# Ten instead of nine of every 64 edge tiles fetched by matmul in the two GIN passes of a graph network

**Profile.** The page is one execution under the profiler, slowest core; times in us unless marked ns, Lnnn a source line. Parts: engine busy times, 40 slices in busy tenths (PEclk is TensorE's granted clock), DMA queues, the critical chain, the costliest instruction groups (busy, mean ns, idle before and its releaser), DMA issues.

```text
span 10227.7 us, 208348 instructions
## 1 busy us (share of the span) xinstructions
PE 7799.2 (76%) x62828; PEld 6996.3 (68%) x62828; DVE 6894.5 (67%) x16446; ACT 2993.8 (29%) x3702; POOL 7173.9 (70%) x7560
## 2 busy tenths in 40 slices
PE   6877787757888888757766777588888878888886
PEld 5776676645666666546666666577777757777775
DVE  4777777756777777655556656677777757777776
ACT  2222222211111111111111111255555535555553
POOL 5777777744777777647777777577777757777775
PEclk6677767766999999968899888799999979999998
DMA  4333333311222222134444444211111111111111
GB/s 111 79 80 80 79 80 80 80 45 31 46 48 46 48 46 48 34 79 103 104 103 104 105 103 104 60 37 37 37 35 37 37 28 36 36 37 37 35 37 29
DMA packets 1226976, 618.83 MB, mean 61 GB/s; under 512 B 1067169, under 2 KB 1095795, under 8 KB 1226116
## 3 DMA queue, kind: packets, MB, share of 16 engines
q0 software_dynamic: 241248, 352.27, 13.6%
q1 hardware_dynamic: 984996, 257.15, 11.2%
HBM read 587.74 MB, written 24.85 MB: 60 GB/s over the span
## 4 chain that ended last, share of the span: by engine, by line
POOL 62%; issue 23%; PE 7%; DVE 3%; DMA 3%; ACT 1%; DVEq 0%; SPq 0%; ACTq 0%; POOLq 0%
POOL work L667 24%; POOL work L692 24%; POOL work L644 14%; DMA work<-kv_table,src_idx 2%; PE psum L970 1%; PE psum L937 1%; PE psum L991 1%; PE psum L1255 1%; PE psum L944 1%; PE psum L1056 1%; PE psum L914 1%; ACT big L761 1%; DVE psum L1394 0%; DVE big L1396 0%; PE psum L950 0%
## 5 line engine op out<-in xcount | busy, mean ns | idle before, releaser
L692 POOL DMA_INDIRECT work<-kv_table,src_idx x3224 | 3042.2, 944 | 1216.3 <-issue 1005.2
L1368 DVE TENSOR_TENSOR acc<-acc,psum 64x128 f32 (+1 forms) x4040 | 1135.4, 281 | 1067.9 <-PE psum L970 882.1
L644 POOL DMA_INDIRECT work<-xt_table,src_idx x1487 | 1408.5, 947 | 544.6 <-issue 452.9
L1255 PE MATMUL psum<-big 128*128 128x192 bf16 x18918 | 1681.6, 251 | 0.0
L1255 PEld LDWEIGHTS psum<-big 128*128 128x128 bf16 x18918 | 1595.6, 100 | 85.6 <-issue 78.3
L667 POOL DMA_INDIRECT work<-x_table,src_idx x1387 | 1311.6, 946 | 452.5 <-issue 420.5
L667 POOL DMA_INDIRECT work<-y_table,src_idx x1387 | 1317.4, 950 | 430.7 <-issue 422.1
L970 PE MATMUL psum<-onehot,work 128*64 128x128 f32 x6464 | 930.1, 306 | 540.8 <-DMA work<-y_table,src_idx 191.5
L1350 DVE TENSOR_TENSOR onehot<-psum,dst_rel 128x1024 f32<-128x1024 f32 x1010 | 1223.7, 1212 | 106.8 <-issue 68.7
L970 PEld LDWEIGHTS psum<-onehot,work 128*64 128x64 f32 x6464 | 821.1, 155 | 623.0 <-issue 428.7
L1368 DVE TENSOR_TENSOR big<-big,psum 64x128 f32 (+1 forms) x4040 | 1136.5, 281 | 20.2 <-DVE acc L1368 20.2
(11 more groups left out here) (250 smaller groups left out, 9599.3 us busy)
## 6 DMA issues: line engine op xcount, KB each, us to landing
work<-q_table SPq DMA_DIRECT2D x3232, 32.0 KB
work<-kv_table,src_idx POOLq DMA_INDIRECT x3224
edge_in<-in_edge_attr_dram SPq DMA_DIRECT2D x201, 256.0 KB
onehot_t<-code_line SPq DMA_DIRECT2D x50, 576.0 KB
edge_in<-in_edge_attr_dram SPq DMA_DIRECT2D x201, 128.0 KB
work<-xt_table,src_idx POOLq DMA_INDIRECT x1487
work<-x_table,src_idx POOLq DMA_INDIRECT x1387
work<-y_table,src_idx POOLq DMA_INDIRECT x1387
```

The source lines that it names most:

```text
L644: pool.indirect_dma_start(gin_rows[:, g % 4, k, :], None, xt_table, bass.IndirectOffsetOnAxis(src_idx[:, t:t + 1], 0)).then_inc(row_gather ...
L692: pool.indirect_dma_start(gathered_rows(u, width)[:, k, :], None, table, bass.IndirectOffsetOnAxis(src_idx[:, t:t + 1], 0)).then_inc(C["ga ...
L1255: mm = nc.tensor.matmul(dense_ps[:, q // 2, q % 2, :], slot(t, s)[:, q * P:(q + 1) * P], parts_of[:, t, :], start=False, stop=t == BLOCKS ...
L1368: nc.vector.tensor_tensor(to, to, of(k)[0:width, 0:P], ALU.add).then_inc(C["added"], 1)
```

**Timings so far.**

| | us |
|---|---|
| median of 3 runs (lowest to highest) | 10235.62 (10232.75 to 10238.06) |
| the profiled execution, its time | 10229.5 |
| its span | 10227.7 |
| GpSimd (POOL) busy in the span | 7173.9 (70%) |
| TensorE (PE) busy | 7799.2 (76%) |
| VectorE (DVE) busy | 6894.5 (67%) |
| ScalarE (ACT) busy | 2993.8 (29%) |

**Computes.**

```python
def _gin_agg(x, src, dst, num_nodes):
    agg = jax.ops.segment_sum(x[src], dst, num_segments=num_nodes)
    return agg + x
x = _gin_agg(x, src, dst, n) @ W1 + b1
x = jax.nn.relu(x)
x = _gin_agg(x, src, dst, n) @ W2 + b2
```

**Change tried.** Ten tiles of a span are multiplied out: the group with r = 7 and two tiles of the next group. The one-hots, the block numbers and the distances are 1280 columns wide instead of 1152, and the block numbers lie in five rows of 256 (258 apart) instead of nine of 128 (130 apart). Four of the ring's 14 slots lie in the layer output at the head of `big`, and VectorE and ScalarE wait for the store that reads it before they fill the ring; two slots in `edge_in` and `window` are given up. Pass 2 keeps its five tiles.

```diff
-WIDE = 9
+WIDE = 10
+LINES = 5
...
-        chosen = big[:, at_ring:at_ring + (RING - 2) * ED // 2].bitcast(bf16).rearrange("p (n e) -> p n e", e=ED)
-        chosen_last = [edge_in[:].rearrange("p u k f -> p (u k f)")[:, 0:ED // 2].bitcast(bf16),
-                       window[:].rearrange("p u k f -> p (u k f)")[:, P:P + ED // 2].bitcast(bf16)]
+        chosen = big[:, at_ring:at_ring + (RING - 4) * ED // 2].bitcast(bf16).rearrange("p (n e) -> p n e", e=ED)
+        chosen_last = big[:, 0:4 * ED // 2].bitcast(bf16).rearrange("p (n e) -> p n e", e=ED)
...
-        distance = edge_words[:, 3 * D:3 * D + ED // 2].bitcast(bf16).rearrange("p (k e) -> p k e", e=P)
+        distance = edge_words[:, 3 * D:3 * D + ED // 2].bitcast(bf16).rearrange("p (k e) -> p k e", k=LINES)
...
-        dense = product[:].rearrange("p u k f -> p (u k) f")[:, 0:WIDE + 1, :]
-        line_all = onehot_t[:].rearrange("p u k e -> p (u k) e")[:, 0:WIDE, :]
-        block_of = message[:].rearrange("p u k f -> p (u k f)")[:, 0:WIDE * (P + 2) // 2].bitcast(bf16).rearrange(
-            "p (k e) -> p k e", e=P + 2)[:, :, 0:P]
+        dense = product[:].rearrange("p u k f -> p (u k) f")[:, 0:WIDE, :]
+        line_all = onehot_t[:].rearrange("p u k e -> p (u k e)")[:, 0:ED].rearrange("p (k e) -> p k e", k=LINES)
+        block_of = message[:].rearrange("p u k f -> p (u k f)")[:, 0:(ED + 2 * LINES) // 2].bitcast(bf16).rearrange(
+            "p (k e) -> p k e", k=LINES)[:, :, 0:ED // LINES]
...
-            return chosen[:, n, :] if n < RING - 2 else chosen_last[n - RING + 2]
+            return chosen[:, n, :] if n < RING - 4 else chosen_last[:, n - RING + 4, :]
...
-            act.wait_ge(dense_sems["parts"], parts_of_pass(G))
+            act.wait_ge(dense_sems["chosen"], chosen_before(G) + 1)
+            act.wait_ge(stored, 16 if G is G0 else 32)
...
-                    if t < TILES and not (g > 0 and r == 0 and k == 0):
+                    if t < TILES and not (g > 0 and r == 0 and k < WIDE - GROUP):
...
-                        for b in range((WIDE + 1) // 2):
+                        for b in range(WIDE // 2):
...
             dve.wait_ge(dense_sems["parts"], parts_of_pass(G))
+            dve.wait_ge(stored, 16 if G is G0 else 32)
             choose(0, 0, 0)
```

More of the change, by code:

```diff
@@ L309, in build_gnn @@
         at_ring = W + BLOCKS * 3 * D // 2
-        chosen = big[:, at_ring:at_ring + (RING - 2) * ED // 2].bitcast(bf16).rearrange("p (n e) -> p n e", e=ED)
-        chosen_last = [edge_in[:].rearrange("p u k f -> p (u k f)")[:, 0:ED // 2].bitcast(bf16),
-                       window[:].rearrange("p u k f -> p (u k f)")[:, P:P + ED // 2].bitcast(bf16)]
-        assert at_ring + (RING - 2) * ED // 2 <= BIGW - NPAD
+        chosen = big[:, at_ring:at_ring + (RING - 4) * ED // 2].bitcast(bf16).rearrange("p (n e) -> p n e", e=ED)
+        chosen_last = big[:, 0:4 * ED // 2].bitcast(bf16).rearrange("p (n e) -> p n e", e=ED)
+        assert at_ring + (RING - 4) * ED // 2 <= BIGW - NPAD and 4 * ED // 2 <= W
         edge_words = edge_t[:].rearrange("p u k f -> p (u k f)")
         zeros = edge_words[0:1].bitcast(bf16)[:, 0:6 * D]
-        distance = edge_words[:, 3 * D:3 * D + ED // 2].bitcast(bf16).rearrange("p (k e) -> p k e", e=P)
+        distance = edge_words[:, 3 * D:3 * D + ED // 2].bitcast(bf16).rearrange("p (k e) -> p k e", k=LINES)
         lane = window[:].rearrange("p u k f -> p (u k f)")[:, 0:1]
         number = window[:].rearrange("p u k f -> p (u k f)")[:, 1:1 + BLOCKS]
-        dense = product[:].rearrange("p u k f -> p (u k) f")[:, 0:WIDE + 1, :]
-        line_all = onehot_t[:].rearrange("p u k e -> p (u k) e")[:, 0:WIDE, :]
-        block_of = message[:].rearrange("p u k f -> p (u k f)")[:, 0:WIDE * (P + 2) // 2].bitcast(bf16).rearrange(
-            "p (k e) -> p k e", e=P + 2)[:, :, 0:P]
+        dense = product[:].rearrange("p u k f -> p (u k) f")[:, 0:WIDE, :]
+        line_all = onehot_t[:].rearrange("p u k e -> p (u k e)")[:, 0:ED].rearrange("p (k e) -> p k e", k=LINES)
+        block_of = message[:].rearrange("p u k f -> p (u k f)")[:, 0:(ED + 2 * LINES) // 2].bitcast(bf16).rearrange(
+            "p (k e) -> p k e", k=LINES)[:, :, 0:ED // LINES]
         dense_ps = psum[:, 2:7, 0:6 * D].rearrange("p b (q f) -> p b q f", f=3 * D)
-        assert WIDE == 2 * 5 - 1
+        assert WIDE == 2 * 5
         gin_rows = work[:, 0:4 * GROUP * D].rearrange("p (s k f) -> p s k f", s=4, k=GROUP)
@@ L602, in pick @@
                             act.wait_ge(dense_sems["mm"], BLOCKS * (turn_of(G) + j) + t - RING + 1)
-                        nc.scalar.activation(slot(t, s).rearrange("p (k e) -> p k e", e=P), distance, ACT.Relu,
+                        nc.scalar.activation(slot(t, s).rearrange("p (k e) -> p k e", k=LINES), distance, ACT.Relu,
                                              bias=number[:, 1:2], scale=-1.0).then_inc(dense_sems["picked"], 1)
@@ L671, in gin_landed @@
         def gin_landed(G, j, r):
-            own = [(2 * GROUP - 1) * SPANS + GROUP, 2 * GROUP * SPANS + GROUP - (GROUPS * GROUP - TILES),
+            own = [(3 * GROUP - WIDE) * SPANS + GROUP, 2 * GROUP * SPANS + GROUP - (GROUPS * GROUP - TILES),
                    2 * GROUP * SPANS, GROUP * SPANS]
             before = gated_all[r % 4] + (0 if G is G0 else own[r % 4])
-            each = [2 * GROUP - 1, 2 * GROUP, 2 * GROUP, GROUP][r % 4]
+            each = [3 * GROUP - WIDE, 2 * GROUP, 2 * GROUP, GROUP][r % 4]
             return 16 * (before + each * j + GROUP * (r // 4 + 1))
@@ L1240, in gathered_group @@
                 pe.wait_ge(row_gathered[r % 4], landed_now)
-                group(SPAN * j + r, r % 2, lambda k: dense[:, GROUP, :] if first_dense and k == 0 else gin_rows[:, r % 4, k, :])
+                group(SPAN * j + r, r % 2, lambda k: dense[:, GROUP + k, :] if first_dense and k < WIDE - GROUP else gin_rows[:, r % 4, k, :])
             def blocks(j, r, s):
@@ L1255, in blocks @@
                         mm = nc.tensor.matmul(dense_ps[:, q // 2, q % 2, :], slot(t, s)[:, q * P:(q + 1) * P],
-                                              parts_of[:, t, :], start=False, stop=t == BLOCKS - 1 and (q % 2 == 1 or q == WIDE - 1))
+                                              parts_of[:, t, :], start=False, stop=t == BLOCKS - 1 and q % 2 == 1)
                     mm.then_inc(dense_sems["mm"], 1)
```

**After the run.** The kernel now needs 0.57% less time.

| | before | after |
|---|---|---|
| median of 6 runs (us) | 10234.19 | 10177.69 |
| lowest to highest | 10231.12 to 10239.59 | 10170.34 to 10179.64 |
| span of the profiled execution | 10227.7 | 10175.0 |

The ratio is 0.9943 (95% interval 0.993 to 0.9956): 56.5 us less, against a forecast of 10174 us.

What follows compares the result with a forecast made beforehand. GpSimd was taken to pace passes 4 and 5, before and after the change. Taking off 50 gathers at 1.248 us each saves 62.4 us, with the other engines' added work hidden, for a forecast of 10174 us, from 10160 to 10206.

Steps and rivals of the forecast that it cites:

- The price of a gather: In passes 4 and 5, one GpSimd gather takes 1.248 us; 50 fewer gathers save 62.4 us.
- The total: Whole kernel: 10174 us, from 10160 to 10206, with chances of 0.87 faster, 0.07 within 0.2% and 0.06 slower.
- TensorE's slack: Passes 4 and 5: 7.5 us a span falls to about 1.9 us, by 4.4 us of matmuls and 1.2 us shorter span.
- The way to the other side: Passes 4 and 5: TensorE becomes the pacer at about 70 us a span, 10306 us; chance of slower 0.06.
- VectorE and the store: Passes 4 and 5: comparisons grow from 737 to 819 ns, covered by VectorE's wait; waiting for the table's store costs nothing.

**Why the prediction was right.**

**Main cause.** The kernel became 56.5 us faster because 50 gathers were taken off GpSimd, which paces passes 4 and 5, the two passes over the edges in the last layer. From first to last gather the two passes shrank by 31.0 and 31.1 us, 62.1 us in all. Dropping the 50 gathers without any work for a tenth tile gave 10173.08 us and the same times from first to last gather as the changed kernel, 1702.0 and 1707.7 us; doing the work of the tenth tile without dropping the gathers gave 10232.99 us against 10231.8 us for the kernel before.

**The price of a gather.** The prediction took 50 gathers at 1.248 us, 62.4 us. It holds within 0.3 us between the first and the last gathers (62.1 us), because the price is busy time plus the gap to the next issue, taken in a stretch where GpSimd hardly waits for anyone. Its busy time alone, 944 ns, would have given 47 us.

**The total.** The forecast took 62.4 us from the 10235.6 us before and rounded up by under 1 us. The medians fell by 56.5 us, 6 us less. In the profiled executions the missing time lies outside the stretches of gathers: the first gather of pass 4 started 7.1 us later (6598.7 against 6591.6 us), and the stretches behind the last gather of each pass were 1.0 and 1.3 us longer. The first instruction that the change touches, a load of block numbers, already started 7.1 us later (6589.5 against 6582.4 us), and four other variants started the first gather between 6594.1 and 6594.7 us, so the 7.1 us look like scatter and not like a cost of the change. How much of the 6 us between the medians is scatter, and how much a cost behind the last gathers, is not shown.

**TensorE's slack.** The prediction set 4.4 us for 49 more matmuls and 1.2 us for the shorter span (of 64 tiles) against 7.5 us in which TensorE waits for gathered rows, and left 1.9 us a span. What was left is 2.8 us: with yet another 49 matmuls (4.3 us) a span, the changed kernel took 10250.81 us, 1.5 us a span longer, and GpSimd began to wait for TensorE. The wait for gathered rows after the change was 3.1 us in pass 4 and 2.2 us in pass 5. The step was too careful by 0.9 us; one reason in the trace is that the matmuls of gathered tiles got faster as TensorE waited less, with a mean of 303 ns before, 295 ns after and 285 ns with the added matmuls. In busy time that is 142 ns before (396.0 us for 2784) and 136 ns after (388.1 us for 2848), or 0.8 us for the 128 of a span, which the sum did not hold. The mechanism, a slack that shrinks but holds, was right.

**The way to the other side.** In the prediction's strongest rival, a doubled wait for VectorE and matmuls of gathered tiles slower by a tenth made TensorE the pacer, at 10306 us. The wait for VectorE stayed at 63 us in 1,500 us and the matmuls sped up, so it did not come about. The threat was real in kind: yet another 49 matmuls a span cost all of the gain (10250.81 us against 10231.8 us for the kernel before).

**VectorE and the store.** The comparison took 803 ns (819 forecast), and VectorE's wait for TensorE fell from 369.2 to 281.6 us without ending. The first comparison of pass 4 started 16.6 us after the first gather, against 16.5 us in the kernel before: the added wait for the store costs nothing visible. ScalarE, which makes two of every seven one-hots, still waited 366.6 us for TensorE (386.5 us before).

**What the prediction did not see.** It scaled the comparison by its columns and said nothing of the new rows of 256; that the rows were harmless was luck as far as the prediction goes. They are what keeps the gain: with the same ten tiles in ten rows of 128, the mean of VectorE's comparison fell from 803 to 484 ns, the mean gather rose from 944 to 1103 ns, and the kernel took 10618.33 us, 440.6 us more than with five rows. By their medians, five rows of 128 (468 ns for 640 columns, in pass 2), nine of 128 (735 ns for 1152) and five of 256 (801 ns for 1280) lie within 3 ns of one line of 0.516 ns a column; ten rows of 128 take 478 ns for 1280. Neither the width nor the length of a row alone accounts for that, since other cases share each; what sets the ten rows apart here is their number, the only even one; no other even number was run.

The Trainium skill (VectorE: DVE Perf Modes, the section on what auto-detection checks) says that an instruction with one source takes a mode with two ports when source and destination lie in SBUF and their outermost dimensions are both even, or equal. The destination here is a single run of 640, 1152 or 1280 columns, and the times of five, nine and ten rows agree. The Trainium skill (SBUF — State Buffer, the section on who interferes with whom) adds that such an instruction and GpSimd exclude each other for the length of an instruction. The longer gathers agree in direction; in size, GpSimd lost 8.6 us a span to comparisons that keep VectorE busy for 14.8 us, and why it is about half is not shown.

**What to carry to other kernels.**

Price work on the pacing engine by its period, busy time plus gap, in a stretch where it never waits for a buffer; multiplied by the count, that gave the saving in these phases to 0.3 us. Read the room of the engine that takes the work over from its waits for the pacer, in each pass by itself, and test it by adding work until the pacer waits. Where VectorE runs beside GpSimd's gathers, try the shape of its operands in the trace of both: the faster instruction can make the kernel slower.

**What the runs showed of the hardware that was not expected.**

The gathers that VectorE holds up do not show in the median: with ten rows it is still 944 ns, with a mean of 1103 ns. Whoever reads medians alone misses 440 us. Also, once the added matmuls had made TensorE the pacer, part of the loss did not lie between the gathers but behind the last one of each pass, 7.4 and 11.9 us of 76.1 us, where GpSimd, which may run three groups ahead, is done and TensorE is not.
